# Routing weights of two feed-forward stages broadcast by DMA instead of by matmuls

### Which function is being tuned?

```python
logits = x @ gate_weight.T
scores = jax.nn.sigmoid(logits)
...
tw = tw / (tw.sum(-1, keepdims=True) + 1e-20) * ROUTED_SCALE
g = jnp.einsum('th,ehi->tei', x, w_gate)
u = jnp.einsum('th,ehi->tei', x, w_up)
eo = jnp.einsum('tei,eih->teh', jax.nn.silu(g) * u, w_down)
cw = (jax.nn.one_hot(topidx, E, dtype=x.dtype) * tw[..., None]).sum(1)
routed = jnp.einsum('te,teh->th', cw, eo)
shared = jax.nn.silu(x @ shared_w_gate) * (x @ shared_w_up) @ shared_w_down
...
out = routed + shared + ANCHOR_ALPHA * anchor
```

### Which lines change?

The weights are turned as float32 in one go, copied to `rT`, stored to a scratch in DRAM, and read back by one DMA per chunk, in which each expert's row of 512 weights goes to all of its 64 (or 32) partitions. These land in a ring of `RING` SBUF buffers: 8 in `L0_ffn`, 10 in `L3_ffn`. The splitting in bf16 parts, the table of ones and the second turn in `L3_ffn` are gone. (The diff also drops the host's making of that table.)

```diff
--- before.py
+++ after.py
@@ -1764,20 +1764,19 @@
     NCHK = dram[tag + "_w_d"].shape[1]
     E, EG = 32, 4
     NW = E + (16 if kind == "moe3" else 0)
-    PER_BLOCK = min(P // NW, 3)
-    BLOCKS = [range(n, min(n + PER_BLOCK, 3)) for n in range(0, 3, PER_BLOCK)]
+    RING = (NCHK - 1) // 2
     routed = [k for k in range(NCHK) if gated and k != NCHK - 1]
     with ExitStack() as ctx:
         st = Stage(nc, ctx, tag)
         s = {n: st.sem(n) for n in (
             "loaded", "consts", "once_step", "first_step", "last_step", "xn_ready", "xt_done", "xt_ready", "up_done", "act_ready",
-            "hidden_ready", "down_done", "y_done", "y_read", "vec_step", "spread_done",
+            "hidden_ready", "down_done", "y_done", "y_read", "vec_step", "stored",
             "logits_done", "logits_ready", "clamped", "exp_ready", "route_ready", "rt_done", "rt_ready")}
         if gated:
-            names = ["w_g", "w_u", "w_d", "w_r", "b_r", "pick"]
+            names = ["w_g", "w_u", "w_d", "w_r", "b_r"]
         else:
             names = ["w_g", "w_d", "b_g", "b_d", "ln_g", "ln_b"]
-        w = {n: st.sb(n, list(dram[f"{tag}_{n}"].shape)) for n in names if n != "pick"}
+        w = {n: st.sb(n, list(dram[f"{tag}_{n}"].shape)) for n in names}
         if not gated:
             raw = {n: st.sb("raw_" + n, list(dram[f"{tag}_q_{n}"].shape), I32) for n in ("w_g", "w_d")}
             xres = [st.sb(f"xres{p}", [P, T, P]) for p in range(2)]
@@ -1789,7 +1788,8 @@
         bn, mv = st.sb("bn", [P, 6]), st.sb("mv", [P, 2])
         gp = [st.ps(f"g{j}", [P, NT]) for j in range(2)]
         up = [st.ps(f"u{j}", [P, NT]) for j in range(2)] if gated else None
-        wb = [st.ps(f"wb{j}", [P, NT]) for j in range(2)] if gated else None
+        wb = [st.sb(f"wb{j}", [P, NT]) for j in range(RING)] if gated else None
+        wb_in = [st.sem(f"wb_in{j}") for j in range(RING)] if gated else None
         yp = st.ps("y", [P, T, P])
         misc = st.ps("misc", [P, NT])
         if gated:
@@ -1804,15 +1804,11 @@
             first8 = st.sb("first8", [P, T, 8])
             marked = st.sb("marked", [P, T, E])
             tot = st.sb("tot", [P, T])
-            weight = st.sb("weight", [P, T, NW])
-            part_b = st.sb("part_b", [P, T, NW], BF16)
-
-            route = [st.sb(f"route{n}", [P, T, P]) for n in range(len(BLOCKS))]
-            rT = [[st.sb(f"rT{n}_{p}", [len(BLOCKS[n]) * NW, NT], BF16) for n in range(len(BLOCKS))] for p in range(2)]
-            pick_f = st.sb("pick", [PER_BLOCK * NW, NCHK - 1, P])
-            pick = st.sb("pick_b", [PER_BLOCK * NW, NCHK - 1, P], BF16)
+            weight = st.sb("weight", [P, T, P])
+            rT = st.sb("rT", [NW, NT])
+            scratch = nc.dram_tensor(f"{tag}_scratch", [2, NW, NT], F32).ap()
             lower = st.sb("lower", [P, EG, EG])
-        n_loads = 16 * (len(w) + (PER_BLOCK + 1 if gated else 2))
+        n_loads = 16 * (len(w) + (1 if gated else 2))
         block = ctx.enter_context(nc.Block())
         tiles = batch // T
 
@@ -1831,6 +1827,10 @@
 
             return (m[1] * NCHK + k) % 2
 
+
+        def owners(k):
+
+            return (2 * k, P // 2) if k < E // 2 else (E + 4 * (k - E // 2), P // 4)
 
         X_TURN, LOGITS, EXP, ROUTE, R_TURN = (1, 2, 3, 4, 12) if gated else (2, None, None, None, None)
 
@@ -1840,22 +1840,38 @@
                 sp.dma_start(w[n][tuple(slice(None) for _ in w[n].shape)], dram[f"{tag}_{n}"]).then_inc(s["loaded"], 16)
             if gated:
                 sp.dma_start(lower[:, :, :], dram["lower"]).then_inc(s["loaded"], 16)
-                for n in range(PER_BLOCK):
-                    sp.dma_start(pick_f[n * NW:(n + 1) * NW, :, :], dram[tag + "_pick"]).then_inc(s["loaded"], 16)
             else:
                 for n in raw:
                     sp.dma_start(raw[n][tuple(slice(None) for _ in raw[n].shape)], dram[f"{tag}_q_{n}"])\
                       .then_inc(s["loaded"], 16)
             sp.wait_ge(s["loaded"], n_loads)
 
+            def spread_weights(m):
+                sp.wait_ge(s["rt_ready"], count(m))
+                sp.dma_start(scratch[m[1] % 2, :, :], rT[:, :]).then_inc(s["stored"], 16)
+                sp.wait_ge(s["stored"], count(m, 16, 16))
+                for k in routed:
+                    if k >= RING:
+                        sp.wait_ge(s["hidden_ready"], count(m, NCHK, k - RING + 1))
+                    elif k and not is_first(m):
+                        sp.wait_ge(s["hidden_ready"], count(m, NCHK, RING + k + 1 - NCHK))
+                    first, rows = owners(k)
+                    sp.dma_start(wb[k % RING][:, :], spread(scratch[m[1] % 2, first:first + P // rows, :], 1, rows))\
+                      .then_inc(wb_in[k % RING], 16)
+
+            if gated:
+                spread_weights((None, 0))
+                with sp.Fori(0, tiles // 2 - 1) as i:
+                    spread_weights((i, 1))
+                    spread_weights((i, 2))
+                spread_weights((None, tiles - 1))
+
         @block.vector
         def _(dve):
             dve.wait_ge(s["loaded"], n_loads)
             once = Chain(dve, s["once_step"])
             if gated:
-                for r in route:
-                    once.link(dve.memset(r[:, :, :], 0.0))
-                once.link(dve.tensor_copy(pick[:, :, :], pick_f[:, :, :]))
+                once.link(dve.memset(weight[:, :, :], 0.0))
                 once.link(dve.memset(first8[:, :, :], -1e30))
             else:
 
@@ -1937,17 +1953,8 @@
                     chain.link(dve.tensor_scalar(tot[:, :], tot[:, :], 1e-20, None, ALU.add))
                     chain.link(dve.reciprocal(tot[:, :], tot[:, :]))
                     chain.link(dve.tensor_scalar(tot[:, :], tot[:, :], 2.5 if kind == "moe0" else 0.2, None, ALU.mult))
-                    chain.link(dve.tensor_tensor(weight[:, :, 0:E], marked[:, :, :], spread(tot[:, :], 2, E), ALU.mult))
-                if part == 7:
-                    for n in range(3):
-                        at = n % PER_BLOCK * NW
-                        dst = route[n // PER_BLOCK][:, :, at:at + NW]
-                        if n < 2:
-                            chain.link(dve.tensor_copy(part_b[:, :, :], weight[:, :, :]))
-                            dve.tensor_copy(dst, part_b[:, :, :])
-                            chain.link(dve.tensor_tensor(weight[:, :, :], weight[:, :, :], part_b[:, :, :], ALU.subtract))
-                        else:
-                            dve.tensor_copy(dst, weight[:, :, :]).then_inc(s["route_ready"], 1)
+                    dve.tensor_tensor(weight[:, :, 0:E], marked[:, :, :], spread(tot[:, :], 2, E), ALU.mult)\
+                       .then_inc(s["route_ready"], 1)
 
             def hidden(chain, m, k):
                 j = buffer_of(m, k)
@@ -1956,8 +1963,8 @@
                     dve.wait_ge(s["down_done"], count(m, NCHK, k - 1))
                 if k in routed:
                     chain.link(dve.tensor_tensor(hid[j][:, :], act_t[j][:, :], up[j][:, :], ALU.mult))
-                    dve.wait_ge(s["spread_done"], count(m, len(routed), k + 1))
-                    dve.tensor_tensor(hid[j][:, :], hid[j][:, :], wb[j][:, :], ALU.mult).then_inc(s["hidden_ready"], 1)
+                    dve.wait_ge(wb_in[k % RING], count(m, 32, 16 * (k // RING) + 16))
+                    dve.tensor_tensor(hid[j][:, :], hid[j][:, :], wb[k % RING][:, :], ALU.mult).then_inc(s["hidden_ready"], 1)
                 else:
                     dve.tensor_tensor(hid[j][:, :], act_t[j][:, :], up[j][:, :], ALU.mult).then_inc(s["hidden_ready"], 1)
 
@@ -1985,15 +1992,15 @@
                         statistics(chain, neighbour(m, -1), k)
                     if gated and behind and k == LOGITS:
                         route_tokens(chain, neighbour(m, 1), 0)
-                    if gated and behind and ROUTE <= k < ROUTE + 7:
+                    if gated and behind and ROUTE <= k < ROUTE + 6:
                         route_tokens(chain, neighbour(m, 1), 1 + k - ROUTE)
 
             once = Chain(dve, s["first_step"])
             if gated:
-                for part in range(8):
+                for part in range(7):
                     route_tokens(once, (None, 0), part)
             experts(once, (None, 0), before=False)
-            per = ((34 if kind == "moe3" else 24) + len(routed) + 1 if gated else 2) + 3 * T
+            per = ((29 if kind == "moe3" else 19) + len(routed) + 1 if gated else 2) + 3 * T
             with dve.Fori(0, tiles // 2 - 1) as i:
                 chain = Chain(dve, s["vec_step"], i, 2 * per)
                 experts(chain, (i, 1))
@@ -2042,10 +2049,9 @@
                 if k == EXP:
                     act.wait_ge(s["clamped"], count(m))
                     act.activation(sig[:, :, :], sig[:, :, :], ACT.Exp).then_inc(s["exp_ready"], 1)
-                if gated and R_TURN <= k < R_TURN + len(BLOCKS):
-                    n = k - R_TURN
```

(25 more changed lines are left out.)

### What does the profiler show before the change?

The page is one execution under the profiler, slowest core; times in us unless marked ns, Lnnn a source line. Parts: engine busy times, 40 slices in busy tenths (PEclk is TensorE's granted clock), DMA queues, the critical chain, the costliest instruction groups (busy, mean ns, idle before and its releaser), DMA issues. The chain is left out here.

```text
span 9827.4 us, 171386 instructions
## 1 busy us (share of the span) xinstructions
PE 7061.7 (72%) x53433; PEld 4772.8 (49%) x53433; DVE 6257.6 (64%) x16011; ACT 4036.9 (41%) x11071; POOL 2096.7 (21%) x2888
## 2 busy tenths in 40 slices
PE   6989998999445558956161000877789688889999
PEld 4657775665334446732030000566556477745554
DVE  6765555665666667857866887577478634455655
ACT  5765553332333334443142000477578544422222
POOL 5852220000000002200002664255156300000000
PEclk9989999999555558978575555677899888889999
DMA  1000000000000000000012001000000000000000
GB/s 32 0 8 14 13 13 20 0 0 2 1 0 0 0 0 16 8 6 0 0 40 76 0 0 34 4 0 0 5 3 0 15 0 0 0 22 0 0 0 18
DMA packets 107221, 86.19 MB, mean 9 GB/s; under 512 B 31946, under 2 KB 95888, under 8 KB 105872
## 3 DMA queue, kind: packets, MB, share of 16 engines
q1 hardware_dynamic: 106670, 80.72, 2.8%
q10 hardware_dynamic: 290, 2.59, 0.1%
HBM read 56.53 MB, written 22.54 MB: 8 GB/s over the span
## 5 line engine op out<-in xcount | busy, mean ns | idle before, releaser
L2058 ACT ACTIVATE L_ffn_act<-L_ffn_g 128x512 f32<-128x512 f32 x608 | 363.0, 597 | 1367.4 <-PE L_ffn_u L2125 1346.6
L1958 DVE TENSOR_TENSOR L_ffn_hid<-L_ffn_act,L_ffn_u 128x512 f32<-128x512 f32 x576 | 395.7, 687 | 591.4 <-ACT L_ffn_act L2058 551.9
L2123 PE MATMUL L_ffn_g<-L_ffn_xT,L_ffn_w_g 128*128 128x512 f32 x1344 | 695.0, 599 | 0.9 <-ACT L_ffn_xT L2036 0.9
L2081 PEld LDWEIGHTS L_ffn_y<-L_ffn_w_d,L_ffn_hid 128*128 128x128 f32 x4864 | 604.8, 191 | 184.2 <-issue 112.8
L3429 PE MATMUL L_attn_out_y<-L_attn_out_w_o,L_attn_out_ot 128*128 128x128 f32 x128 | 50.9, 502 | 893.6 <-ACT L_attn_out_ot L3418 893.6
L2081 PE MATMUL L_ffn_y<-L_ffn_w_d,L_ffn_hid 128*128 128x128 f32 x4864 | 676.0, 282 | 18.1 <-DVE L_ffn_hid L1960 16.0
L2125 PE MATMUL L_ffn_u<-L_ffn_xT,L_ffn_w_u 128*128 128x512 f32 x1216 | 621.9, 593 | 0.0
L370 POOL TENSOR_TENSOR L_xattn_xn<-x_all,rstd_all 128x128 f32 (+1 forms) x64 | 25.5, 398 | 2197.3 <-ACT L_xattn_keys L474 2197.3
L3429 PEld LDWEIGHTS L_attn_out_y<-L_attn_out_w_o,L_attn_out_ot 128*128 128x128 f32 x128 | 32.0, 310 | 909.5 <-ACT L_attn_out_ot L3418 895.3
L1960 DVE TENSOR_TENSOR L_ffn_hid<-L_ffn_hid,L_ffn_wb 128x512 f32<-128x512 f32 x576 | 396.0, 687 | 64.8
L3802 PE MATMUL L_attn_ptp<-ident,L_attn_A 128*128 128x128 f32 x512 | 125.6, 427 | 408.8 <-DVE L_attn_A L3635 408.8
(11 more groups left out here) (669 smaller groups left out, 19754.9 us busy)
## 6 DMA issues: line engine op xcount, KB each, us to landing
L_xattn_kraw<-in_ctx_slots SPq DMA_DIRECT2D x64, 77.0 KB, 2.3
L_xattn_vmain<-in_ctx SPq DMA_DIRECT2D x128, 32.0 KB
L_xattn_vrest<-in_ctx SPq DMA_DIRECT2D x256, 6.5 KB
L_xattn_rzd<-L_xattn_rz SPq DMA_DIRECT2D x64, 64.0 KB, 1.9
L_attn_scratch_q<-L_attn_in_conv_q SPq DMA_DIRECT2D x16, 256.0 KB, 2.4
L_attn_scratch_k<-L_attn_in_conv_k SPq DMA_DIRECT2D x16, 256.0 KB, 2.8
L_attn_scratch_v<-L_attn_in_conv_v SPq DMA_DIRECT2D x16, 256.0 KB, 3.1
L_attn_rec_k<-L_attn_scratch_k SPq DMA_DIRECT2D x1, 4096.0 KB
```

The lines of the kernel that those rows point to most:

```text
L1958: chain.link(dve.tensor_tensor(hid[j][:, :], act_t[j][:, :], up[j][:, :], ALU.mult))
L2058: act.activation(act_t[j][:, :], gp[j][:, :], ACT.Silu).then_inc(s["act_ready"], 1)
L2081: last = pe.matmul(yp[:, t, :], hid[j][:, t * P:(t + 1) * P], w["w_d"][:, k, :], start=(k == 0 and t == 0), stop=(gated and k == NCHK - 1) ...
L2123: last = pe.matmul(gp[j][:, :], w["w_g"][:, k, :], xT[p][:, :], start=True, stop=True)
```

### What were the times without the change?

| what | value |
|---|---|
| median of 3 runs | 9826.27 us (9819.85 to 9827.52) |
| profiled execution | 9829.28 us |
| its span | 9827.4 us |
| TensorE busy | 7061.7 us, 72% of the span |
| VectorE busy | 6257.6 us, 64% |
| ScalarE busy | 4036.9 us, 41% |
| one tile of `L3_ffn`, 8905 to 8977 us | 72.0 us: TensorE busy 71.64, VectorE 42.78, ScalarE 19.00, granted clock 1.00 |
| 200 us of `L0_ffn`, 1900 to 2100 us | TensorE busy 196.62, VectorE 132.86, ScalarE 63.35, granted clock 1.00 |

### What was predicted before the run?

TensorE was taken to bound both routed stages. Savings of 264 us, less 106 given back, plus 20 already waited and 8 at the stages' start, made 186 us: 9640 us predicted, 9580 to 9705 in 8 cases of 10.

### What happened to the run time?

Slower: a run takes 10.4% more time than it did.

The changed kernel takes 10845.13 us (median of 4 runs, 10842.9 to 10866.0) against 9825.32 us for the kernel before, run beside it: a ratio of 1.1044, 95% interval 1.1024 to 1.1063. It is 10% slower.

What follows compares the result with a forecast made beforehand.

Steps and rivals of the forecast that it cites:

- TensorE bounds both stages: In both routed stages, L0_ffn and L3_ffn, TensorE was said to be busy all the time at the full clock.
- the broadcast matmuls take 0.63 and 0.22 us of a chunk: TensorE's weight broadcasts in L3_ffn and the earlier stage; removing them was to save 202 and 56 us.
- the routing work on VectorE is no longer covered: Next tile's routing between chunks' multiplies: TensorE waits 4.6 us per tile in the later stage, about 1.5 in the earlier.
- 0.5 at the tile's start: TensorE waiting for the residual at each tile's start in the routed stages, some 0.5 us.
- The sum without waits for transfers: Whole kernel: 264 - 106 + 20 + 8 = 186 us saved, predicting 9640 us.
- 256 KB transfers, issued seven chunks ahead, land in time: Weight read-backs in both stages, one per chunk of 2.7 us, issued seven chunks and more ahead, should cause no waiting.
- The way to the other side: One row read by 64 partitions takes over 3.5 us, transfers serial: both stages at that pace, about 9,950 us; slower 0.07.
- The chance of 7% for a slower kernel: Whole kernel: slower 0.07, against 0.90 for faster by over 0.2% and 0.03 for within 0.2%.

### Why was the prediction wrong?

The main cause: the read-backs of the weights, 256 KB for each chunk, ran on two of the 16 DMA engines (512 of the 576; the 64 of the anchors ran on four). Their source is two expert rows with 64 copies each, in that order, and the transfer was divided by the first of these, so each of two engines moved 64 packets of 2 KB at about 84 ns, 5.35 us in all, where a chunk of the kernel would have taken 2.61 us. VectorE's second multiply waited 1569 us for the weights, and the kernel took 10845 us instead of 9825. Four things show it. The DMA share was 0.13 of 16 engines at 49 GB/s, and doubled to 98 GB/s for about 11 us a tile, the time that two further engines need for the four chunks whose source has four rows. With the same bytes read as 64 copies of the pair of rows (over nine tenths of the engines busy at once), the kernel took 9635 us and the waits were 3.3 us. With 128 distinct rows under a first dimension of two it stayed at 10869 us. With four rows of 32 copies in every transfer it took 9693 us, at 98 GB/s. The pace of two engines also gives the loss: it adds about 27 us to each of 16 tiles of `L3_ffn` and 37 us to each of 16 of `L0_ffn`, about 1020 us.

This is what the Trainium skill states, in "DMA: Bandwidth & Descriptors", section "Why a DMA increments its semaphore by 16 and not by 1": the number of engines of a transfer is the largest one up to 16 that divides the slowest dimension (other than 1) of both its sides. For two rows into 128 partitions that is 2, for four it is 4, for 64 copies first it is 16. The traces agree with all three: 0.13 of 16 engines; 98 GB/s, twice as much; over 0.9 of the engines busy at the height of a burst.

Point by point:

- That TensorE bounds both stages and that the broadcast matmuls take 0.63 and 0.22 us of a chunk: right, and a little low for the later stage. Without waits for transfers a chunk of `L3_ffn` took 2.61 us (forecast 2.71, before 3.34), so the two matmuls had cost 0.73 and not 0.63 us.
- That the routing work on VectorE is no longer covered and gives part of this back: right in kind and size. With the transfers on all engines a tile of `L3_ffn` took 62.2 to 62.7 us, above the 55 us of 21 chunks of 2.61, and TensorE was busy for 66.18 of 72 us, so idle for about 5.0 us a tile (forecast 4.6 for the routing and 0.5 at the tile's start). In `L0_ffn` it was busy for 749.89 of 792 us, idle for about 2.6 us a tile (forecast 1.5 and 0.5). The sum without waits for transfers was 9640 us, and 9635 us was measured in that variant (9612 to 9719); that it came within 5 us is luck, as single terms are off by more and the runs scatter by 107 us.
- That 256 KB transfers, issued seven chunks ahead, land in time: wrong, and this is the step that failed. Issuing ahead hides how long one transfer takes, not how many a tile needs. The ring was full of outstanding transfers, and the queue moved one in 5.35 us while the compute wanted one in 2.61 us. The forecast named the transfer's bytes and its lead but no rate, and put the term at nothing without looking at how the source is laid out. The stores of 256 KB in the profile before, which landed in 2.4 to 3.1 us, have another layout and could not have given it.
- The way to the other side was named, with transfers one after another at the stages' pace, but for another reason (one row read by many partitions), which the run with distinct rows refutes, and with too mild a pace: from 3.5 us on, with 9950 us for it, where it was 5.35 us and 10845 us. With 16 routed chunks of 5.35 us, 86 of the 88 us of a tile of `L0_ffn` follow. The chance of 7% for a slower kernel was far too low for a step on which everything hung and which no row showed.

The lower clock of TensorE in the slow kernel (0.86 to 0.88 in both stages, 1.00 before) goes with its waits: with the transfers on all engines it was 0.99 and 0.97 over the two stages. By the trace it seems to have cost little of its own, as landings came every 5.35 us and the multiply waited for them in 534 of 576 cases; no run tried it apart.

### What carries over to other kernels?

Before a transfer is put on a path that repeats, work out its rate and not only its delay: prefetching helps only while transfers finish at least as fast as they are used up. For a broadcast look at the first dimension of the source pattern; here, with the copies (64) put before the rows (2) and the consumer's rows laid out to match, the same bytes ran on all engines, and a loss of 10% became a gain of 1.9% (ratio 0.981, interval 0.9735 to 0.9885). A steady DMA share of two sixteenths, beside an engine that waits for nearly every landing, is how transfers confined to two engines looked in this profile.

### What did the runs show of the hardware?

A queue that falls behind also holds up its issuer and what is issued behind it. The instruction that issues a read-back on SyncE took 5.16 us in the median in the slow kernel and 0.51 us with all engines in use. The small store of the turned weights (96 KB), which the next tile's read-backs wait for, landed 11.5 us after its issue where it took 1.9 us with all engines in use, though it has 48 rows of its own to divide. The tile view of `L_ffn_scratch` in the slow kernel has the issue of the read-backs in ns, and issue to landing in us for the stores of both stages; it has no landing times for the read-backs:

```profile
L1859 SPq DMA_DIRECT2D L_ffn_wb<-L_ffn_scratch x576: 487/5157/7402, 1603.4 to 10803.2; - x192
...
DMA to landing us min/median/max: 1.8/11.8/15.8
```

VectorE's second multiply took 692 to 693 ns with the weights in SBUF, as against 687 ns with them in PSUM, so the move of the weights out of PSUM gained nothing there. TensorE's granted clock fell to the lower of its two levels within single chunks. Here are three stretches of 3 us in `L3_ffn` of the slow kernel; the clock is the third number from the end:

```profile
9955.00:9958.00 3.00, 0.94 (x7) 0.94 (x8) 1.66 (x3) 0.22 (x1) 0.00 (x0) 0.96 0.13 49
9958.00:9961.00 3.00, 3.00 (x7) 1.35 (x6) 1.11 (x3) 0.00 (x0) 0.00 (x0) 0.50 0.13 49
9961.00:9964.00 3.00, 2.21 (x12) 1.36 (x11) 2.15 (x19) 0.60 (x1) 0.00 (x0) 0.98 0.13 48
```

After a wait of 2.47 us it stood at 0.50, 1.2 GHz, for the whole of the next 3 us, and was back near 1.00, 2.4 GHz, in the 3 us behind them.
